# Adding five expert layers' sums to x inside those layers, with two reorderings elsewhere

## The chip, the cores and the metric

The kernel runs as one program on the 8 cores of a Trainium2 chip. Cores 0 to 3 work on one row of the input and cores 4 to 7 on the other; each core computes the whole layer chain for its row and stores a quarter of the last layer's output. The metric is the device time in microseconds of the slowest core. Engines are called PE (TensorE), DVE (VectorE), ACT (ScalarE), POOL (GpSimd) and SP (SyncE, which issues the DMAs here).

## What is computed

x has 1024 tokens of 128 features for each core. Twelve half layers are added to it, each on a layer norm of x:

```python
x = x + 0.5 * ffn(norm(x));      x = x + retention(norm(x));  x = x + 0.5 * ffn(norm(x))
x = x + 0.5 * moe1(norm(x));     x = x + window(norm(x));     x = x + 0.5 * moe1(norm(x))
x = x + 0.5 * moe2(norm(x));     x = x + gated(norm(x));      x = x + 0.5 * moe2(norm(x))
x = x + 0.5 * choice(norm(x));   x = x + feature(norm(x));    x = x + 0.5 * choice(norm(x))
# moe: out = sum over 8 experts e of weight[token, e] * (hidden_e(norm(x)) @ down_e)
```

moe1 and moe2 choose two experts for a token; choice lets each expert choose its tokens. The norms' weight and bias are one and zero.

## The kernel before

**Stages.** Each half layer is a stage with programs for the five engines, closed by a barrier of all engines (`Stage.__exit__`, L74). Ahead of each stage runs a norm stage. Before a stage or norm begins, `Stage.__enter__` counts the semaphores used since the last clearing; above 88 it clears them, with one more barrier (L69). x lies in SBUF by tokens (`x_residual`, 8 tiles of 128 tokens).

**Full norm** (`norm_stage`, L121 to L251). PE turns the layer's sums `y_features` from features to tokens, two tiles (a pair) at a time. DVE adds a pair to x (L171), takes statistics of its two tiles (L177) and gathers them into moments (L183). ACT takes the root (L222), DVE the reciprocal (L190) and the shift (L196); ACT and POOL normalise a tile each (L228, L249); PE turns the result back and ACT and DVE copy it to `xn_features` (L233, L201). The four pairs are pipelined. SP issues the next stage's first loads; the stage ends only when the issues are done and its own loads (`loads`, not `ahead`) have landed.

**Short norm** (`normalise_stage`, L253 to L320). It is used where the stage before has already added to x and left `moments_of_x`: one root for all tiles (L306), one reciprocal (L292), one shift (L294), then eight tiles over three engines and eight turns. Before, it serves the layers that follow the attentions.

**Expert stages.** `split_experts_stage` (moe1), `gated_experts_stage` (moe2) and `choice_experts_stage` (the first choice layer) run over 8 experts, two groups of 512 tokens, and chunks of 128 hidden features (4 in moe1 and choice, 2 in moe2). In PE's loop over k, `ups(k)` makes a chunk and `down_product(k - 3)` uses the chunk three steps earlier. An expert's sum for one group is a step, 16 in all. DVE multiplies a step by the tokens' weights into one of two buffers `scaled` (L1369, L846, L1108), and POOL adds it to `y_features` (L1424, L903, L1156). The steps 14 and 15 come last. Step 15 is scaled by DVE after the very last down product, and DVE adds it itself (L1375, L852, L1114).

**Retention** (`retention_attention`, L1645). PE makes queries, keys and token-wise keys and values for group 0 and then group 1; ACT rounds and masks the queries and copies the values (`take_values`, L1807); DVE makes `k_decayed` pair by pair (`take_keys`, L1835). Then a loop over 8 tiles: PE's scores of the tile after, the state's update, the output from the state, and the values; DVE multiplies the scores by the decay (`probs`, L1867), then makes `fresh` (L1871) and the new state (L1874).

**Last choice layer** (`own_choice_stage`, L1439). DVE searches each expert's threshold in 8 rounds; a round opens with a comparison over all tokens (L479), PE sums it over partitions (`sum_round`, L485), and DVE closes it (L491, L492). After the rounds `keep_own` makes the weights (last instruction L539). PE has 16 chunks k of ups and downs among which the rounds' sums are placed by hand, and at its end turns the weights. Only then does DVE weigh 16 tiles into the output (L1609), which SP stores.

Of the kernel before, what the change touches and what calls it, by code (L numbers as in the profile page):

```python
# [17 lines left out]
P = 128  # L18
# [13 lines left out]
E = 8  # L32
# [595 lines left out]

def matrix_loads(chip, raw_up, up_names, raw_down, down_name):
# [19 lines left out]
def gated_experts_stage(chip, name, norm, mode, router_name, hidden_dim, up_names, down_name):  # L649
# [9 lines left out]
    with Stage(chip, name) as st:  # L659
# [34 lines left out]
        stashed, scaled_done, added, y_zeroed = st.sem("stashed"), st.sem("scaled_done"), st.sem("added"), st.sem("y_zeroed")  # L694
        block = st.block()
# [49 lines left out]
        def _(pe):  # L745
# [90 lines left out]
        def _(dve):  # L836
            def scale(step):
# [26 lines left out]
            for j in range(LAST):  # L864
# [19 lines left out]
                for step in scales_at(j):  # L884
                    scale(step)

        @block.gpsimd
        def _(pool):
# [25 lines left out]
            for j in range(LAST):  # L914
# [3 lines left out]
                for step in scales_at(j):  # L918
                    if step != scale_order[-1]:
                        add(step)  # L920


def choice_experts_stage(chip, name, norm, router_name, hidden_dim, up_name, down_name):
# [12 lines left out]
    with Stage(chip, name) as st:  # L936
# [28 lines left out]
        stashed, scaled_done, added, y_zeroed = st.sem("stashed"), st.sem("scaled_done"), st.sem("added"), st.sem("y_zeroed")  # L965
        block = st.block()
# [42 lines left out]
        def _(pe):  # L1009
# [34 lines left out]
            for k in range(CHUNKS + AHEAD):  # L1044
# [4 lines left out]
                if k in ROUND_AT:  # L1049
                    sum_round(pe, ROUND_AT.index(k))  # L1050
                if k >= AHEAD:
                    down_product(k - AHEAD)

# [43 lines left out]
        def _(dve):  # L1097
            def scale(step):
# [11 lines left out]
                if step == STEPS - 1:  # L1110
                    y = chip.yT[:, cols_of(g)]
                    dve.wait_ge(scaled_done, STEPS)
                    dve.wait_ge(added, STEPS - 1)
                    dve.tensor_tensor(y, y, scaled[:, step % 2, :], ALU.add)  # L1114
# [16 lines left out]
            for j in range(FIRST_PARTED, CHUNKS + AHEAD):  # L1131
# [4 lines left out]
                if j in SCALE_AT:  # L1136
                    scale(SCALE_AT.index(j))

        @block.gpsimd
        def _(pool):  # L1140
# [29 lines left out]
            for step in range(SOON, STEPS - 1):  # L1170
# [3 lines left out]
def split_experts_stage(chip, name, norm, mode, router_name, hidden_dim, up_names, down_name):  # L1174
# [9 lines left out]
    with Stage(chip, name) as st:  # L1184
# [32 lines left out]
        stashed, scaled_done, added, y_zeroed = st.sem("stashed"), st.sem("scaled_done"), st.sem("added"), st.sem("y_zeroed")  # L1217
        block = st.block()
# [49 lines left out]
        def _(pe):  # L1268
# [32 lines left out]
            for k in range(CHUNKS + AHEAD):  # L1301
# [3 lines left out]
                if k < CHUNKS:  # L1305
                    ups(k)
                if k >= AHEAD:
                    down_product(k - AHEAD)

# [44 lines left out]
        def _(dve):  # L1354
# [5 lines left out]
            def scale(step):  # L1360
# [10 lines left out]
                if n == STEPS - 1:  # L1371
                    y = chip.yT[:, cols_of(g)]
                    dve.wait_ge(scaled_done, STEPS)
                    dve.wait_ge(added, STEPS - 1)
                    dve.tensor_tensor(y, y, scaled[:, n % 2, :], ALU.add)  # L1375
# [11 lines left out]
            for j in range(LAST):  # L1387
# [16 lines left out]
                for step in scales_at(j):  # L1404
                    scale(step)

        @block.gpsimd
        def _(pool):
# [21 lines left out]
            for j in range(LAST):  # L1430
# [3 lines left out]
                for step in scales_at(j):  # L1434
                    if step != scale_order[-1]:
# [3 lines left out]
def own_choice_stage(chip, name, norm, router_name, hidden_dim, up_name, down_name):  # L1439
# [7 lines left out]
    with Stage(chip, name) as st:  # L1447
# [33 lines left out]
        SUM_AT = [0, 1, 2, 4, 5, 6, 8, 9]  # L1481
# [34 lines left out]
        def _(pe):  # L1516
# [43 lines left out]
            pe.wait_ge(picked, 1)  # L1560
            for t in range(OWN_TILES):
                mm = nc_t(pe, weights_by_token[:, t, :], weights_picked[:, t * P:(t + 1) * P], chip)
            mm.then_inc(weights_turned, 1)
# [81 lines left out]
def retention_attention(chip, norm):  # L1645
# [5 lines left out]
    with Stage(chip, "retention") as st:  # L1651
# [81 lines left out]
        def _(pe):  # L1733
# [74 lines left out]

# [1642 lines left out]
```

## Time and profile before

| what | us |
|---|---|
| median of 3 runs | 1282.57 (1279.84 to 1285.96) |
| the profiled execution's own time | 1269.78 |
| its span on the slowest core (6) | 1268.0 |
| spans of the eight cores | 1258.5 to 1268.0 |
| PE, DVE, ACT, POOL busy, share of the span | 89%, 65%, 52%, 26% |

Times in rows are microseconds from the span's start on core 6. A row of the timeline has start, length, engine with line, operation, what it writes and reads, a count, and in brackets the idle time before it and what ended that. A merged row spans its instructions from the first start to the last end.

### The profile page before, as it was taken

Reading aid. Unit: us, or ns where it says so; the run is one execution under the profiler, and the core shown is the slowest. Engines: PE = TensorE matmul, PEld = TensorE weight load, DVE = VectorE, ACT = ScalarE, POOL = GpSimd, SP = SyncE. Lnnn points to the kernel's source line nnn. Section 1 sums busy time; section 2 is a strip of 40 time slices with the busy share of each in tenths; the row PEclk is TensorE's granted clock in tenths of the full one; section 3 lists DMA queues with packets and bytes.
Section 4 is the critical chain, followed back from the end, with each engine's and each line's share of the span. In section 5 each row is a group of like instructions: output and inputs, shape, how many; then the busy total and the mean of one; then the engine's idle time right before and its main releaser. Section 6 shows DMA issues by size and latency. Waiting matters only on the chain. (4 is left out here: it accounts for less than half of the span.)

```text
span 1268.0 us, 19434 instructions; the slowest of 8 cores (1258.5 to 1268.0 us)
## 1 busy us (share of the span) xinstructions
PE 1129.3 (89%) x6870; PEld 866.7 (68%) x6870; DVE 821.7 (65%) x1797; ACT 659.5 (52%) x1339; POOL 328.1 (26%) x320
## 2 busy tenths in 40 slices
PE   6768999978879999799799999799799979999977
PEld 2444788845657878677577777677566758899866
DVE  2673789858987798757554434457655967555456
ACT  3415666558986665565563232375456768411132
POOL 0201245330003353127331221126413633200020
PEclk9787999978998999899799899889799989999969
DMA  1103700030008200160400000060303020000040
GB/s 42 46 18 103 230 1 1 1 92 2 3 14 235 86 1 1 34 201 1 135 10 2 3 3 3 14 217 4 102 34 134 1 75 1 1 1 2 1 136 5
DMA packets 34798, 63.26 MB, mean 50 GB/s; under 512 B 6590, under 2 KB 16802, under 8 KB 34380
## 3 DMA queue, kind: packets, MB, share of 16 engines
q1 hardware_dynamic: 34702, 62.02, 16.0%
q8 instruction: 55, 0.90, 0.3%
q14 instruction: 41, 0.34, 0.1%
HBM read 61.45 MB, written 0.56 MB: 49 GB/s over the span
## 5 line engine op out<-in xcount | busy, mean ns | idle before, releaser
L1634 PE MATMUL banks<-moe_a_xn_high,moe_a_w_up_high 128*128 128x512 f32 x256 | 124.2, 485 | 0.0
L1635 PE MATMUL banks<-moe_a_xn_low,moe_a_w_up_high 128*128 128x512 f32 x256 | 102.6, 401 | 0.0
L1636 PE MATMUL banks<-moe_a_xn_high,moe_a_w_up_low 128*128 128x512 f32 x256 | 102.5, 400 | 0.0
L1634 PE MATMUL banks<-moe_b_xn_high,moe_b_w_up_high 128*128 128x512 f32 x192 | 83.0, 432 | 0.7 <-DVE moe_b_xn_low L860 0.6
L1635 PE MATMUL banks<-moe_b_xn_low,moe_b_w_up_high 128*128 128x512 f32 x192 | 76.7, 400 | 0.0
L1636 PE MATMUL banks<-moe_b_xn_high,moe_b_w_up_low 128*128 128x512 f32 x192 | 76.4, 398 | 0.0
L319 POOL TENSOR_SCALAR norm_xn<-x_residual,norm_rstd,norm_shift 128x128 f32<-128x128 f32 x8 | 4.0, 509 | 264.4 <-DVE norm_shift L294 264.4
L324 PE MATMUL banks<-ident,norm_xn 128*128 128x128 f32 x96 | 29.1, 433 | 45.4 <-ACT norm_xn L228 30.5
L1634 PEld LDWEIGHTS banks<-moe_a_xn_high,moe_a_w_up_high 128*128 128x128 f32 x256 | 49.8, 195 | 21.1 <-issue 12.2
L1635 PEld LDWEIGHTS banks<-moe_a_xn_low,moe_a_w_up_high 128*128 128x128 f32 x256 | 49.8, 195 | 21.0 <-issue 12.5
L2112 ACT ACTIVATE window_expd<-window_biased,window_low 128x256 f32<-128x256 f32 (+1 forms) x128 | 61.9, 490 | 4.3 <-DVE window_low L2155 4.3
L1341 ACT ACTIVATE moe_a_silu<-banks 128x512 f32<-128x512 f32 x64 | 38.2, 598 | 46.3 <-PE banks L1636 46.3
L1341 ACT ACTIVATE moe_b_silu<-banks 128x512 f32<-128x512 f32 x64 | 38.2, 598 | 46.3 <-PE banks L1636 46.3
L1357 DVE TENSOR_TENSOR moe_a_hidden_low<-moe_a_full,moe_a_hidden_high 128x512 fp32r<-128x512 f32 x64 | 59.8, 936 | 0.0
L1357 DVE TENSOR_TENSOR moe_b_hidden_low<-moe_b_full,moe_b_hidden_high 128x512 fp32r<-128x512 f32 x64 | 59.8, 936 | 0.0
L1392 DVE TENSOR_TENSOR moe_b_full<-moe_b_silu,banks 128x512 f32<-128x512 f32 x64 | 43.8, 684 | 22.4 <-ACT moe_b_silu L1341 21.3
L1392 DVE TENSOR_TENSOR moe_a_full<-moe_a_silu,banks 128x512 f32<-128x512 f32 x64 | 43.8, 684 | 22.2 <-ACT moe_a_silu L1341 21.2
L1636 PEld LDWEIGHTS banks<-moe_a_xn_high,moe_a_w_up_low 128*128 128x128 f32 x256 | 49.6, 194 | 11.0
L1082 ACT ACTIVATE moe_a_hidden<-banks 128x512 f32<-128x512 f32 x64 | 38.1, 597 | 32.8 <-PE banks L1636 31.2
L324 PEld LDWEIGHTS banks<-ident,norm_xn 128*128 128x128 f32 x96 | 15.1, 202 | 57.6 <-ACT norm_xn L228 41.8
L2889 POOL TENSOR_TENSOR gla_square<-gla_square 128x512 f32<-128x512 f32 (+2 forms) x24 | 19.7, 819 | 121.9 <-ACT gla_square L2816 120.7
L2155 DVE CUSTOM_DVE_ANT_0 window_biased<-banks,window_slope 128x256 f32<-128x256 f32 (+1 forms) x128 | 44.5, 404 | 3.2 <-PE banks L2033 3.0
(556 smaller groups left out, 3224.4 us busy)
## 6 DMA issues: line engine op xcount, KB each, us to landing
moe_a_weight<-weights_by_expert SPq DMA_DIRECT2D x24, 512.0 KB, 9.4
moe_b_weight<-weights_by_expert SPq DMA_DIRECT2D x16, 512.0 KB, 9.6
moe_a_raw_up<-in_moe_up SPq DMA_DIRECT2D x2, 1024.0 KB, 11.2
moe_a_raw_down<-in_moe_down SPq DMA_DIRECT2D x2, 1024.0 KB, 13.3
window_slope<-in_win_slope SPq DMA_DIRECT2D x1, 2048.0 KB, 10.2
moe_b_raw_up<-in_moe_up SPq DMA_DIRECT2D x2, 1024.0 KB, 11.7
moe_b_raw_down<-in_moe_down SPq DMA_DIRECT2D x2, 1024.0 KB, 13.5
moe_a_raw_up<-in_moe_up SPq DMA_DIRECT2D x3, 512.0 KB, 6.7
```

The lines of the kernel that those rows point to most:

```text
L319: pool.tensor_scalar(xn[:, t, :], chip.x[:, t, :], rstd[:, t:t + 1], shift[:, t:t + 1], ALU.mult, ALU.add).then_inc(ready["pool"], 1)
L324: return pe.transpose(out, in_, chip.ident[0:in_.shape[0], 0:in_.shape[0]])
L1082: act.activation(hidden[:, j % HB, :], up_bank(j), ACT.Gelu).then_inc(hidden_done, 1)
L1341: act.activation(silu[:, j % AHEAD, :], up_bank(j, 0), ACT.Silu).then_inc(silu_done, 1)
L1357: dve.tensor_tensor(hidden[1][:, k % HB, :], full[:, k % AHEAD, :], hidden[0][:, k % HB, :].bitcast(F32), ALU.subtract).then_inc(hidden_do ...
L1392: dve.tensor_tensor(full[:, j % AHEAD, :], silu[:, j % AHEAD, :], up_bank(j, 1), ALU.mult).then_inc(full_done, 1)
L1634: pe.matmul(out, w_high, x_high, start=first, stop=False)
L1635: pe.matmul(out, w_high, x_low, start=False, stop=False)
L1636: return pe.matmul(out, w_low, x_high, start=False, stop=last)
L2112: act.activation(expd[s % 2][:, h, blocks_of(n), :], biased[s % 2][:, h, blocks_of(n), :], ACT.Exp, bias=low[:, s % 2, h:h + 1], scale=-1. ...
L2155: last = dve.tensor_tensor_reduce(biased[s % 2][:, h, blocks_of(n), :].rearrange("p a j -> p (a j)"), scores_at(s)[:, h], slope[:, r, h, b ...
L2889: pool.tensor_tensor(square[:, 0:left_over, :], square[:, 0:left_over, :], square[:, left_over:2 * left_over, :], ALU.add).then_inc(square ...
```

## The change

It does four things. First, the five stages moe1 (both), moe2 (both) and the first choice layer get `residual_programs`: in the stage's tail PE turns the sums by matrix products with the identity, four products for each group from `y_features` and four from the still separate last step of that group (`scaled`), both into the same bank. DVE then adds each pair to x, takes statistics and moments. The last steps 14 and 15 are no longer added to `y_features`. Second, the norms of window, moe2 a, gated, choice and feature become short norms. Third, in retention the values of group 1 are taken before the high mask of group 1, and `take_keys` of pairs 2 and 3 moves behind the first tile's `probs`; PE waits for all keys and values behind `scores(1)` and no longer before. Fourth, in the last layer the rounds' sums come every third piece (ups or downs), and the weights are turned before the last down product. Each expert stage also has three more semaphores, and a short norm has 8 where a full one has 11.

```diff
+    def turn_sums(pe, g):
+        pe.wait_ge(added, STEPS - GROUPS - 1 + g)
+        for q in pairs_of(g):
+            for half in range(2):
+                t = 2 * q + half
+                pe.matmul(turned(q, half), chip.yT[:, t * P:(t + 1) * P], chip.ident[:, :], start=(half == 0), stop=False,
+                          skip_group_check=True)
+    def turn_last(pe, g):
+        pe.wait_ge(scaled_done, STEPS - GROUPS + 1 + g)
...
+            turn.then_inc(y_turned, 1)
+    def add_to_x(dve, g):
+        for q in pairs_of(g):
+            own = chip.x[:, 2 * q:2 * q + 2, :].rearrange("p t d -> p (t d)")
+            dve.wait_ge(y_turned, q + 1)
+            dve.scalar_tensor_tensor(own, chip.psum[:, bank_of(q), 0:2 * P], 0.5, own, ALU.mult, ALU.add).then_inc(x_added, 1)
+            dve.wait_ge(x_added, q + 1)
+            for t in range(2 * q, 2 * q + 2):
+                last = dve.bn_stats(stats[:, t, :], chip.x[:, t, :])
+            last.then_inc(stats_done, 1)
+            dve.wait_ge(stats_done, q + 1)
+            for t in range(2 * q, 2 * q + 2):
+                dve.bn_aggr(chip.moments[:, t, :], stats[:, t, :])
...
+        TURN_FIRST = CHUNKS + (1 if NC == 4 else 2)
...
+                if k == TURN_FIRST:
+                    pe.wait_ge(hidden_done, CHUNKS - 2)
+                    turn_sums(pe, 0)
+                    turn_last(pe, 0)
                 if k >= AHEAD:
                     down_product(k - AHEAD)
+            turn_sums(pe, 1)
+            turn_last(pe, 1)
...
-                if n == STEPS - 1:
-                    y = chip.yT[:, cols_of(g)]
-                    dve.wait_ge(scaled_done, STEPS)
-                    dve.wait_ge(added, STEPS - 1)
-                    dve.tensor_tensor(y, y, scaled[:, n % 2, :], ALU.add)
...
                 for step in scales_at(j):
                     scale(step)
+                if j == CHUNKS:
+                    add_to_x(dve, 0)
+            add_to_x(dve, 1)
...
                 for step in scales_at(j):
-                    if step != scale_order[-1]:
+                    if scale_order.index(step) < STEPS - GROUPS:
                         add(step)
...
+            def sum_between(piece):
+                if piece % SUM_EVERY == 0 and piece // SUM_EVERY < ROUNDS:
+                    sum_round(pe, piece // SUM_EVERY)
             for k in range(STEPS):
-                if k in SUM_AT:
-                    sum_round(pe, SUM_AT.index(k))
+                sum_between(2 * k)
                 if k + 2 < STEPS:
                     ups(k + 2)
+                sum_between(2 * k + 1)
+                if k == STEPS - 1:
+                    pe.wait_ge(picked, 1)
+                    for t in range(OWN_TILES):
+                        mm = nc_t(pe, weights_by_token[:, t, :], weights_picked[:, t * P:(t + 1) * P], chip)
+                    mm.then_inc(weights_turned, 1)
                 down_product(k)
...
             scores(0)
             pe.wait_ge(k_low, GROUPS)
-            pe.wait_ge(k_ready, PAIRS)
-            pe.wait_ge(v_ready, TILES)
             for n in range(TILES):
                 if n < LAST_TILE:
                     scores(n + 1)
+                    if n == 0:
+                        pe.wait_ge(k_ready, PAIRS)
+                        pe.wait_ge(v_ready, TILES)
...
+                if n == 0:
+                    for q in range(PAIRS // GROUPS, PAIRS):
+                        take_keys(q)
...
-            scale = ADDED if n in (1, 4, 7, 10) else 1.0 if n % 3 == 1 else 0.5
+            scale = ADDED if n in (1, 3, 4, 5, 6, 7, 8, 9, 10) else 1.0 if n % 3 == 1 else 0.5
```

In the choice stage the first turns and `add_to_x(0)` stand at CHUNKS + 1, one step before scaling step 15; in the split and gated stages `add_to_x(0)` stands at CHUNKS, two steps before it.

## Rows read from the trace of the kernel before

**Rows 1.** The page's first part: busy time of each engine, share, instructions.
```profile
PE 1129.3 (89%) x6870; PEld 866.7 (68%) x6870; DVE 821.7 (65%) x1797; ACT 659.5 (52%) x1339; POOL 328.1 (26%) x320
```

**Rows 2.** Timeline: end of the second moe1 stage, its full norm, next stage's first work.
```profile
525.50 0.69 DVE L1369 TENSOR_TENSOR moe_b_scaled<-banks,moe_b_weight 128x512 f32<-128x512 f32 x1 [1.20 <-issue]
526.23 0.69 DVE L1375 TENSOR_TENSOR y_features<-y_features,moe_b_scaled 128x512 f32<-128x512 f32 x1
527.18 1.28 ACT L222 ACT_TABLE_LOAD   x1 [3.91 <-PEq L74]
...
534.92 0.30 ACT L802 CAST moe_a_w_down_high<-moe_a_raw_down 128x128 fp32r<-128x128 f32 x1 [0.27 <-PEq L74]
```

**Rows 3.** Timeline: the short norm ahead of the second moe1 stage.
```profile
376.82 1.28 ACT L306 ACT_TABLE_LOAD   x1 [3.45 <-PEq L74]
...
378.12 0.30 ACT L306 ACTIVATE norm_std<-moments_of_x,eps 128x8 f32<-128x8 f32 x1
...
382.02 0.78 PE L446 MATMUL banks<-moe_b_wr,xn_features 128*128 128x8 f32 x3 [0.76 <-PEq L74]
382.22 0.62 ACT L1319 CAST moe_b_w_up_high<-moe_b_raw_up 128x512 fp32r<-128x512 f32 x1 [0.98 <-DMA moe_b_raw_down<-in_moe_down]
```

**Rows 4.** Timeline: retention's end, first and last of four pairs added to x.
```profile
84.61 0.42 DVE L1902 TENSOR_TENSOR x_residual<-banks,x_residual 128x256 f32<-128x256 f32 x1 [0.34 <-PE banks L1799]
...
87.98 0.39 DVE L1902 TENSOR_TENSOR x_residual<-banks,x_residual 128x256 f32<-128x256 f32 x1
```

**Rows 5.** Timeline: turn to add in a full norm; 16 records of f32 products.
```profile
527.22 1.07 PE L324 MATMUL banks<-ident,y_features 128*128 128x128 f32 x8 [1.81 <-PEq L74]
527.67 0.42 DVE L171 SCALAR_TENSOR_TENSOR x_residual<-banks,x_residual 128x256 f32<-128x256 f32 x1 [0.75 <-PE banks L324]
...
634.13 1.92 PE L2412 MATMUL banks<-gla_sums,gla_chunks_g 128*16 128x128 f32 x16
```

**Rows 6.** Timeline: end of the first moe2 stage.
```profile
610.11 0.68 DVE L846 TENSOR_TENSOR moe_a_scaled<-banks,moe_a_weight 128x512 f32<-128x512 f32 x1
...
612.24 0.69 DVE L852 TENSOR_TENSOR y_features<-y_features,moe_a_scaled 128x512 f32<-128x512 f32 x1 [0.24 <-POOL y_features L903]
```

**Rows 7.** Timeline: the last down product of the first choice stage.
```profile
1017.59 1.02 PE L1034 MATMUL banks<-moe_a_hidden,moe_a_raw_down 128*128 128x512 f32 x2
```

**Rows 8.** Window's full norm: last load issued (timeline), SP's wait (waits: us, times, longest), next stage.
```profile
269.43 0.44 SPq L148 DMA_DIRECT2D window_bo<-in_win_bo  x1
...
SPq L74 <- DMA window_is_low<-in_is_low: 2.6, 1, 2.6
...
272.85 1.28 ACT L2123 ACT_TABLE_LOAD   x1 [0.27 <-PEq L74]
```

**Rows 9.** Timeline: first and last load that SP issues in the gated norm; a later wait.
```profile
614.38 0.33 SPq L146 DMA_DIRECT2D gla_wd<-in_gla_wd  x1
...
619.43 0.65 SPq L148 DMA_DIRECT2D gla_wo<-in_gla_wo  x1
...
633.64 0.21 DVE L2615 CAST gla_chunks_halves_of<-gla_chunks_halves_raw 4x128 fp32r<-4x128 f32 x1 [2.29 <-DMA gla_fills_marks_raw<-in_gla_marks]
```

**Rows 10.** The semaphore clearing's barrier by its line: count, ns min/median/max, first and last start.
```profile
L69 SPq DRAIN  x4: 7/7/7, 263.9 to 1208.9; - x4
```

**Rows 11.** Timeline: retention, the first two tiles' scores and probs.
```profile
49.96 2.48 DVE L1867 TENSOR_TENSOR retention_probs<-banks,retention_decay 128x512 f32<-128x512 f32 x4
51.38 0.80 PE L1749 MATMUL banks<-retention_q_masked_high,retention_k_high 32*128 32x512 f32 x4 [2.96 <-DVE retention_probs L1867]
...
54.58 2.48 DVE L1867 TENSOR_TENSOR retention_probs<-banks,retention_decay 128x512 f32<-128x512 f32 x4
```

**Rows 12.** Timeline: last layer, the eighth round's sum, the weights, the weighing.
```profile
1248.64 0.38 PE L485 MATMUL banks<-moe_b_enough,moe_b_same_row 128*128 128x1 f32 x2 [0.38 <-DVE moe_b_enough L481]
...
1257.24 0.41 DVE L539 TENSOR_TENSOR moe_b_weights_picked<-moe_b_rows_own,moe_b_above_own 8x256 f32<-8x256 f32 x1
...
1261.52 4.22 DVE L1609 SCALAR_TENSOR_TENSOR moe_b_x_own<-banks,moe_b_half_weights,moe_b_x_own 128x128 f32<-128x128 f32 x16
```

More of the change, by code:

```diff
@@ L626, in router_programs, with residual_programs, pairs_of, turned @@
             last_trial_rows, pick_rows, keep_own)), (combT, comb_copied)
+def residual_programs(chip, st, scaled, added, scaled_done, bank_of):
+    stats = st.sb("stats", [P, TILES, 6])
+    y_turned, x_added, stats_done = st.sem("y_turned"), st.sem("x_added"), st.sem("stats_done")
+    STEPS = E * GROUPS
+    def pairs_of(g):
+        return range(g * PAIRS // GROUPS, (g + 1) * PAIRS // GROUPS)
+    def turned(q, half):
+        return chip.psum[:, bank_of(q), half * P:(half + 1) * P]
+    def turn_sums(pe, g):
[8 more added lines that the diff above has]
+        for q in pairs_of(g):
+            for half in range(2):
+                t = 2 * q + half - g * TILES // GROUPS
+                turn = pe.matmul(turned(q, half), scaled[:, g, t * P:(t + 1) * P], chip.ident[:, :], start=False, stop=(half == 1),
+                                 skip_group_check=True)
+            turn.then_inc(y_turned, 1)
+    def add_to_x(dve, g):
+        for q in pairs_of(g):
+            own = chip.x[:, 2 * q:2 * q + 2, :].rearrange("p t d -> p (t d)")
[8 more added lines that the diff above has]
+                dve.bn_aggr(chip.moments[:, t, :], stats[:, t, :])
+    return turn_sums, turn_last, add_to_x
 def matrix_loads(chip, raw_up, up_names, raw_down, down_name):
@@ L965, in choice_experts_stage @@
         stashed, scaled_done, added, y_zeroed = st.sem("stashed"), st.sem("scaled_done"), st.sem("added"), st.sem("y_zeroed")
+        turn_sums, turn_last, add_to_x = residual_programs(chip, st, scaled, added, scaled_done, lambda q: (6, 7, 3, 1)[q])
         block = st.block()
@@ L1137, in _ @@
                     scale(SCALE_AT.index(j))
+                if j == CHUNKS + 1:
+                    add_to_x(dve, 0)
+            add_to_x(dve, 1)
         @block.gpsimd
@@ L1169, in _ @@
             lows(E - 1)
-            for step in range(SOON, STEPS - 1):
+            for step in range(SOON, STEPS - GROUPS):
                 add(step)
@@ L1217, in split_experts_stage, with residual_bank @@
         stashed, scaled_done, added, y_zeroed = st.sem("stashed"), st.sem("scaled_done"), st.sem("added"), st.sem("y_zeroed")
+        TURN_FIRST = CHUNKS + (1 if NC == 4 else 2)
+        def residual_bank(q):
+            return 2 * place_of(CHUNKS - 3 + q // 2) + q % 2
+        turn_sums, turn_last, add_to_x = residual_programs(chip, st, scaled, added, scaled_done, residual_bank)
         block = st.block()
@@ L1405, in _ @@
                     scale(step)
+                if j == CHUNKS:
+                    add_to_x(dve, 0)
+            add_to_x(dve, 1)
         @block.gpsimd
@@ L1559, in _ @@
             turn_product(E - 1)
[L1560 to L1563, printed above, removed]
         @block.scalar
@@ L1807, in take_values, with mask_high @@
                 act.copy(own_values(t), token_bank(t // 2)[:, t % 2, 1].rearrange("p (r h e) -> p r h e", r=ROWS, e=DH0)).then_inc(v_ready, 1)
+            def mask_high(g):
+                for s in range(SLOTS):
+                    act.activation(q_masked[0][:, s, cols_of(g)], q_parts[0][:, cols_of(g)].bitcast(F32), ACT.Copy,
+                                   scale=own_slot[:, s:s + 1]).then_inc(masked_high, 1)
             for g in range(GROUPS):
```

38 lines of the change are left out of this document (21 added, 17 removed).

## The prediction

> **What bounds the kernel now.** I read the page's first part, then the timelines around every stage's end. PE is busy for 89% of the span [rows 1], so a change that adds no long product can only win or lose where PE has nothing dense to do: at the ends of stages, in the norms and at the few waits in a stage. The expert stages' middles are untouched by the diff. A stage's end is one serial chain, because every engine meets at the barrier. In a split stage DVE idles 1.20 us, scales step 15 when the last down product is through (525.50), adds it (to 526.92), and the norm opens 0.26 us later; the next stage's first work comes at 534.92, so a full norm costs 7.74 [rows 2]. The short norm costs 382.02 - 376.82 = 5.20, of which 1.28 is a table load that nothing covers there and that the full norm hides [rows 3]. So an exchange gives back 2.54, not the four pairs' whole time. The question is what the same four pairs cost in the tail.
>
> **Prices used.** A pair added, with statistics and moments, written as in the new `add_to_x`, takes (87.98 - 84.61) / 3 = 1.12 us of DVE [rows 4]. From the first of eight turns to DVE's add are 0.45 us. An f32 product of 128 columns is two records; 16 records take 1.92, so 0.24 a product and 1.9 us for a group's eight, while a transpose takes half [rows 5]. From the end of scaling step 15 to the first add of the second group I take 0.75: 0.45 for two transposes, 0.24 because these are two products, and a little for the wait (bounds 0.5 and 1.2, the latter with PE at its low clock).
>
> **Tail of a split stage, twice.** DVE is free at 524.30 (its idle before 525.50). Now come two pairs, 2.24, to 526.5; scaling follows at 526.5 and no longer at 525.50; the add of 0.69 falls away; then 0.75 for the turn and 2.24 for two pairs. The end moves from 526.92 to 530.2, +3.3 [rows 2, 4, 5]. PE's eight products of the first group (1.9) stand ahead of the last two downs, where PE waits for DVE about as long as DVE idles later (1.2); they put the last down back by some 0.5, which the pairs cover. POOL no longer adds step 14 beside DVE's last subtractions, which I value at 0.1. I take +3.2 each, +6.4. Queued behind the new waits on DVE is only the scaling of step 15, and PE's turns of group 1 wait for that.
>
> **Tail of a gated stage, twice.** Here the first group's last step is scaled only at 610.11 to 610.79, the last down stands on PE behind the turns that wait for it, and the old end is 612.24 + 0.69 = 612.93 [rows 6]. The first pair can start at 610.79 + 0.75 = 611.5 and two end at 613.75; scaling 0.69 to 614.45; turn 0.75; two pairs to 617.45. That is +4.5 each, +9.0. The last down (put back to about 612.7) hides under the two pairs.
>
> **Tail of the choice stage, once.** The last product ended at 1018.61 [rows 7], and scaling and add made 1020.07. The turns (1.9) go between the last downs, about 1.4 ahead of 1018.3, so the last product ends near 1020.5. DVE's first pairs end at 1020.75, scaling at 1021.45, turn 1022.2, two pairs 1024.45: +4.4. Tails together +19.8, bounds +11.3 (all of the first group's work covered: only 0.75 + 2.24 less the old add, 2.26 each) and +23.
>
> **Norms.** Moe2 a, choice and feature: 2.54 each, -7.6. Window: SP's issues end at 269.87 and it then waits 2.6 for its last own load, to about 272.4; the stage opens at 272.85 [rows 8]. The load was issued from the norm's start, so the short norm ends no earlier than that: -0.1. Gated: SP issues eleven loads, from 614.38 to 620.08, 5.7 us, and with 0.4 for the barrier the norm takes 6.1 where it took 8.0: -1.9 [rows 9]. But DVE waits there 2.29 at 633.64 for loads that share the DMA engines with 2.5 MB issued before. If these land as late as now, relative to the norm's start, DVE's wait grows by what PE gained. I take half, +1.0, bounds 0 and 1.9. Choice: the nearest case, the short norm before moe1, shows ACT waiting 0.98 for the first matrices [rows 3]; PE's logits cover most of it, +0.2, bounds 0 and 1.0. Norms together -8.4.
>
> **Semaphores.** By the code, used since the last clearing when the last layer begins: before 11 + 35 in the choice stage and 44 in the feature stage, 90, above 88, so it clears. Now 8 + 38 and 41, 87: it doesn't. The same count puts the other three clearings where they were, and it gives the four drains that the trace shows [rows 10]. A clearing costs the difference between the gap with one, 612.93 to 614.38, 1.45, and the gap without, 0.26 [rows 2, 6, 9]: -1.2. Nothing hides it.
>
> **Retention.** The first tile's scores end on PE at 51.38 - 2.96 = 48.42, but DVE starts `probs` at 49.96, since it stood behind values and keys of group 1 [rows 11]. Now it starts at 48.5. The two pairs of keys (0.76 together, by the wait they made) come behind it and PE's update waits for them; `fresh` and state follow, and the second `probs` starts about 53.0 and not 54.58: -1.6. ACT's masks are moved back by a microsecond, needed only for tile 4. Bounds 0 (the keys' place behind `probs` eats it) and -2.3 (PE's pause of 2.96 shrinks and its clock stays high).
>
> **Last layer.** The eighth sum comes at 1248.64 and the weights are ready at 1257.65 [rows 12], 9.0 later, DVE's own chain. Three pieces (0.86 each) for a round are about one DVE round when PE is fast, and a little more when slow at the start; I get the eighth sum at 1248.8, no change. But PE now turns the weights as soon as they are there, waiting ahead of the last down, and DVE weighs from 1257.8 + 0.6 = 1258.4 and not from 1261.52: -3.1. The last down and two turns (1.8 us) hide under the 4.22 us of weighing; without that cover they would cost it. Bounds -1.0 and -3.6.
>
> **Sum.** 19.8 - 8.4 - 1.2 - 1.6 - 3.1 = +5.5. The profiled execution took 1269.78, so 1275.3 by its own time. The median of the runs, 1282.57, lies 12.8 above that execution; moved by the same amount it gives 1288.1.
>
> **The rivals.** First, faster: the first group's work in the tail is wholly covered, in all five. For it speaks that DVE and PE both idle near the last downs; against it that DVE's idle is 1.2 and its new work 2.24. Then the tails are +11.3 and the sum is -3.0: 1279.6; it decides from the point at which two pairs end before the last product. Second, slower: transfers and no longer arithmetic set where stages open, at their upper bounds, gated +0.9, choice +0.8, and 0.5 in feature, whose wide matrices arrive during the norm. SP's waits speak for it [rows 8, 9]; sum +7.7, 1290.3. Third, the reorderings do not do what they say, because in retention the keys become the late input and in the last layer the rounds go three slow pieces apart: 0 and -1.0 in place of -4.7, sum +9.2, 1291.8. Fourth, a table load in the short norm is followed by an emptying of ACT as long as the load. Five times 1.28 is 6.4, sum +11.9, 1294.5. Against it: the root starts at 378.12, 0.02 after the load's end [rows 3].
> The Trainium skill, ScalarE: Activation LUTs, section "What ACT_TABLE_LOAD costs", gives about 1.28 us for the load and about 1.38 for a drain at every switch. Its load agrees with the row; its drain does not show there behind the load. Added in five norms it would be an estimate of 6.9 us.
>
> **How the numbers follow.** Forecast 0.50 (1285 to 1291), faster rival 0.20, transfers 0.13, reorderings 0.10, table 0.02, other 0.05, mostly a shorter tail. About 0.5%, 6.4 us, is what a measurement of this kernel can tell from no change: the bounds are 1276.2 and 1289.0. Above 1289.0 lie a quarter of the forecast and the three slower rivals, 0.38; below 1276.2 the faster rival's far end, 0.09; between them 0.53. The range runs from 1277 to 1294; the likeliest case's own is 1285 to 1291.
>
> **What would show it.** In the profile after: two pairs ahead of scaling step 15 and two after it, split tail 3.2 longer, gated 4.5, choice 4.4; five norms with a root for 8 tiles, the window's still ended by a load's landing; three clearings and not four; the second `probs` 4.5 after the first, which starts 1.5 sooner; weighing 0.7 after the weights. It is wrong if pairs take other than 1.12, if scaling isn't delayed by them, or if the low clock lasts longer or shorter after the new norms, which I hold for even.

## The result and the profile after

The ratio of the runs after to the runs before is 1.0077, 95% interval 1.0054 to 1.0099: slower by 0.8%, some 9.9 us on 1284.5. The medians of this comparison are 1287.36 after and 1284.48 before (18 runs each, slow ones among them, where the ratio goes by the fast runs alone). The forecast was 1288.1 and a change within 0.5%: the time lies in the range, the change doesn't.

The profiled execution of the changed kernel took 1286.38 us. Its cores, from the view that lists them (span, mean granted TensorE clock):

```profile
core 0: 1266.7 us, clock 0.930
core 1: 1271.6 us, clock 0.929
core 2: 1270.8 us, clock 0.925
core 3: 1267.9 us, clock 0.932
core 4: 1261.1 us, clock 0.933
core 5: 1270.0 us, clock 0.928
core 6: 1282.3 us, clock 0.907
core 7: 1284.6 us, clock 0.906
```

Before, the eight cores had 1258.5 to 1268.0 us and clocks of 0.918 to 0.929. Now six cores have a mean of 1268.0, where the eight of before have 1262.4: +5.6. Cores 6 and 7 stand some 15 us above that, and the slowest core is the metric. The table by windows of core 7 and then of core 4 (us, busy time and count of PE, PEld, DVE, ACT and POOL, then the granted clock, DMA share and GB/s) shows what those two have:

```profile
310.00:320.00 10.00, 9.46 (x115) 6.78 (x114) 9.23 (x42) 10.00 (x38) 0.00 (x0) 0.81 0.01 2
430.00:440.00 10.00, 10.00 (x40) 8.29 (x39) 5.94 (x9) 5.98 (x12) 4.29 (x3) 0.81 0.00 0
450.00:460.00 10.00, 9.81 (x44) 7.83 (x43) 9.85 (x12) 5.72 (x10) 6.95 (x5) 1.00 0.00 1
```

```profile
310.00:320.00 10.00, 8.55 (x118) 6.10 (x115) 9.78 (x46) 10.00 (x37) 0.00 (x0) 1.00 0.01 2
```

On cores 6 and 7 the granted clock never passes 0.81 from 280 to 443 us, the window stage and the first third of moe1_b, while PE is busy nearly all of the time. This is called a stretch at 0.81 below. On the other six cores the clock stands at 1.00 there, outside pieces at 0.50 around the norm and early in the window stage, which the two have as well. The Trainium skill, TensorE: Matmul & The Clock Gate, section "Seeing it yourself", has this level: a peak-current limit that takes a whole die to 13/16 once three of its cores run dense matmuls. The level agrees (0.81). The extent doesn't here: cores 4 and 5 of the same die keep 1.00, and the stretch ends while the load goes on (PE is busy for 9.81 of the 10 us from 450).

The rest is read on core 4, which has no such stretch. The page's first part, for [rows 1]:

```profile
PE 1125.0 (89%) x6990; PEld 873.6 (69%) x6990; DVE 824.6 (65%) x1787; ACT 651.1 (52%) x1309; POOL 318.5 (25%) x305
```

The tail of the second moe1 stage, timeline of DVE with ACT's table load, for [rows 2]:

```profile
519.54 0.42 DVE L663 SCALAR_TENSOR_TENSOR x_residual<-banks,x_residual 128x256 f32<-128x256 f32 x1
...
521.80 0.66 DVE L1441 TENSOR_TENSOR moe_b_scaled<-banks,moe_b_weight 128x512 f32<-128x512 f32 x1
523.26 0.42 DVE L663 SCALAR_TENSOR_TENSOR x_residual<-banks,x_residual 128x256 f32<-128x256 f32 x1 [0.81 <-PE banks L655]
...
525.35 0.25 DVE L670 BATCH_NORM_AGGREGATE moments_of_x<-moe_b_stats 128x2 f32<-128x6 f32 x2
525.87 1.28 ACT L306 ACT_TABLE_LOAD   x1 [7.06 <-PEq L74]
527.16 0.30 ACT L306 ACTIVATE norm_std<-moments_of_x,eps 128x8 f32<-128x8 f32 x1
```

Two pairs stand ahead of the scaling and two behind it. The turn costs 0.81 of idle DVE. The table load of 1.28 is uncovered, and the root starts 0.01 after its end.

The tail of the first moe2 stage and of the first choice stage, timeline of DVE, for [rows 6, 7]:

```profile
606.28 0.68 DVE L904 TENSOR_TENSOR moe_a_scaled<-banks,moe_a_weight 128x512 f32<-128x512 f32 x1
607.77 0.42 DVE L663 SCALAR_TENSOR_TENSOR x_residual<-banks,x_residual 128x256 f32<-128x256 f32 x1 [0.81 <-PE banks L655]
...
610.03 0.66 DVE L904 TENSOR_TENSOR moe_a_scaled<-banks,moe_a_weight 128x512 f32<-128x512 f32 x1
611.49 0.42 DVE L663 SCALAR_TENSOR_TENSOR x_residual<-banks,x_residual 128x256 f32<-128x256 f32 x1 [0.81 <-PE banks L655]
...
613.59 0.25 DVE L670 BATCH_NORM_AGGREGATE moments_of_x<-moe_a_stats 128x2 f32<-128x6 f32 x2
...
1016.28 0.42 DVE L663 SCALAR_TENSOR_TENSOR x_residual<-banks,x_residual 128x256 f32<-128x256 f32 x1 [1.71 <-PE banks L655]
...
1018.54 0.66 DVE L1170 TENSOR_TENSOR moe_a_scaled<-banks,moe_a_weight 128x512 f32<-128x512 f32 x1
1020.01 0.42 DVE L663 SCALAR_TENSOR_TENSOR x_residual<-banks,x_residual 128x256 f32<-128x256 f32 x1 [0.81 <-PE banks L655]
```

In the gated stage the end comes 6.88 after the first group's scaling is through (606.96 to 613.84), before it came 2.14 after.

For [rows 8 to 10]: SP's wait in the window norm (waits: us, times, longest) and the stage's opening; gated norm, SP's first and last load and the next stage's first product; DVE's wait for the marks; the clearing's barrier (count, ns, first and last start):

```profile
SPq L74 <- DMA window_is_low<-in_is_low: 1.2, 1, 1.2
...
272.67 1.28 ACT L2207 ACT_TABLE_LOAD   x1 [1.71 <-PEq L74]
...
615.30 0.33 SPq L274 DMA_DIRECT2D gla_wd<-in_gla_wd  x1
...
620.95 0.64 SPq L276 DMA_DIRECT2D gla_wo<-in_gla_wo  x1
...
622.08 0.58 PE L2607 MATMUL banks<-gla_wd,xn_features 128*128 128x16 f32 x2 [2.33 <-PEq L74]
...
DVE gla_chunks_halves_of L2699 <- DMA gla_fills_marks_raw<-in_gla_marks: 3.5, 1, 3.5
...
L69 SPq DRAIN  x3: 7/7/7, 265.3 to 904.2; - x3
```

Three clearings, as counted. SP issues for 6.3 us in the gated norm. The wait for the marks is 4.6 in the mean of the eight cores (3.5 to 5.7), where it was 2.7 (1.0 to 3.9); in the repeat below it is 3.8 (1.9 to 5.3).

Retention's first tiles and the last layer, timeline, for [rows 11, 12]:

```profile
48.49 2.48 DVE L1948 TENSOR_TENSOR retention_probs<-banks,retention_decay 128x512 f32<-128x512 f32 x4 [1.07 <-PE banks L1824]
50.89 0.75 DVE L1916 TENSOR_TENSOR retention_k_decayed<-banks,retention_k_decay 128x256 f32<-128x256 f32 x2
...
52.82 2.48 DVE L1948 TENSOR_TENSOR retention_probs<-banks,retention_decay 128x512 f32<-128x512 f32 x4
...
1245.10 0.28 PE L485 MATMUL banks<-moe_b_enough,moe_b_same_row 128*128 128x1 f32 x2
...
1253.60 0.41 DVE L539 TENSOR_TENSOR moe_b_weights_picked<-moe_b_rows_own,moe_b_above_own 8x256 f32<-8x256 f32 x1
1254.60 4.23 DVE L1684 SCALAR_TENSOR_TENSOR moe_b_x_own<-banks,moe_b_half_weights,moe_b_x_own 128x128 f32<-128x128 f32 x16
```

The first `probs` starts 1.47 sooner than before, the second 4.33 after the first, and weighing 0.59 after the weights.

**By stage.** A stage is taken from its first product to DVE's last work in it, with the adds and moments of the new tails (the last layer to the end of the span), and a norm from there to the next stage's first product. Means are over the cores without a 0.81 stretch in that stage: up to 16 of two executions after (the second is the repeat below), 8 before.

| Term | Predicted | Before | After | Measured |
|---|---|---|---|---|
| tail moe1_a, moe1_b | +3.2 each | 144.00, 145.22 | 147.31, 148.51 | +3.3, +3.3 |
| tail moe2_a, moe2_b | +4.5 each | 78.06, 78.30 | 83.02, 82.90 | +5.0, +4.6 |
| tail first choice stage | +4.4 | 107.94 | 112.45 | +4.5 |
| norm window | -0.1 | 9.21 | 8.19 | -1.0 |
| norm moe2_a | -2.54 | 8.02 | 5.46 | -2.6 |
| norm gated | -1.9 | 9.47 | 8.07 | -1.4 |
| norm choice | -2.54 | 9.54 | 6.78 | -2.8 |
| norm feature | -2.54 | 10.19 | 8.02 | -2.2 |
| gated stage (marks) | +1.0 | 195.64 | 197.33 | +1.7 |
| feature stage's opening | 0 | 177.68 | 178.37 | +0.7 |
| choice start | +0.2 | in its tail | | |
| clearing (last norm) | -1.2 | 6.67 | 5.60 | -1.1 |
| retention | -1.6 | 50.83 | 49.25 | -1.6 |
| last layer | -3.1 | 51.69 | 48.04 | -3.7 |
| sum | +5.5 | | | +6.7 |

The parts that the change leaves alone add 0.7, most of it in the second ffn stage (23.84 to 24.29) and in the window stage (101.68 to 101.92).

### The profile page after: what moved, and what is told of

Same layout as the page of the kernel before. It is cut to its first block and busy times, and to the rows that moved or that the text cites. A ratio compares the mean times of both kernels' runs of the same rounds, so it can differ in the third digit from the quotient of the medians.

```text
span 1284.6 us, 19600 instructions; the slowest of 8 cores (1261.1 to 1284.6 us)
## 1 busy us (share of the span) xinstructions
PE 1150.3 (90%) x6990; PEld 892.5 (69%) x6990; DVE 824.3 (64%) x1787; ACT 651.7 (51%) x1309; POOL 317.3 (25%) x305
## 5 line engine op out<-in xcount | busy, mean ns | idle before, releaser
L319 POOL TENSOR_SCALAR norm_xn<-x_residual,norm_rstd,norm_shift 128x128 f32<-128x128 f32 x18 | 9.0, 507 | 338.4 <-DVE norm_shift L294 338.4
L324 PE MATMUL banks<-ident,norm_xn 128*128 128x128 f32 x96 | 25.4, 427 | 57.0 <-DVE norm_xn L298 41.0
## 6 DMA issues: line engine op xcount, KB each, us to landing
moe_b_weight<-weights_by_expert SPq DMA_DIRECT2D x16, 512.0 KB, 10.2
moe_a_raw_down<-in_moe_down SPq DMA_DIRECT2D x2, 1024.0 KB, 13.9
window_slope<-in_win_slope SPq DMA_DIRECT2D x1, 2048.0 KB, 10.4
```

Of the source, the lines that this page charges most:

```text
L324: return pe.transpose(out, in_, chip.ident[0:in_.shape[0], 0:in_.shape[0]])
```

## The experiments

Theory 1: on a core without a 0.81 stretch the sum of the parts holds. Theory 2: the stretch comes with either kernel and sets a run's time; 2a, that it comes from the short window norm; 2b, that it comes whatever the norm is. Theory 3, formed after the first two groups of experiments, is about a second stretch. Each run lists span and mean granted clock of every core. "Undisturbed" below is a core whose mean clock is above 0.918; in the profiled executions these have no stretch at 0.81, those from 0.896 to 0.918 one (but core 4 of the kernel before, at 0.918, has none), and those from 0.878 to 0.896, called the lower class, two. Cores below 0.878 are left aside. The kernel before, run beside all of these (98 runs), has 298 undisturbed cores with a mean of 1262.4; its four groups give 1262.6, 1262.3, 1262.4 and 1262.2, so such a mean is steady to some tenths there; with 15 to 50 cores I take it to 1 us.

**The parts apart.** `e1`: the changed kernel with retention and the last layer as before. Two pieces of the edit against the changed kernel:

```diff
+            pe.wait_ge(k_ready, PAIRS)
+            pe.wait_ge(v_ready, TILES)
             for n in range(TILES):
                 if n < LAST_TILE:
                     scores(n + 1)
-                    if n == 0:
-                        pe.wait_ge(k_ready, PAIRS)
-                        pe.wait_ge(v_ready, TILES)
...
             for k in range(STEPS):
-                sum_between(2 * k)
+                if k in SUM_AT:
+                    sum_round(pe, SUM_AT.index(k))
```

> Only the five tails and short norms, with retention and the last layer as before. Theory 1 (the sum of the prediction holds for a core whose granted clock never stands at 0.81): tails +19.8, norms -8.4, clearing -1.2, so +10.2 on such a core against before, mean near 1272.6 where before's eight cores have 1262.4. Theory 2 (what the sum left out is a stretch of 160 us at a granted clock of 0.81, which costs the core that has it about 15 us and so sets the run's time): some cores of most runs show a mean clock near 0.907 and stand 12 to 16 us above the others; the run's ratio to before is 1.008 to 1.014. Rival: there is no such stretch here, the run stays at 1.008 and all cores have a mean clock over 0.92.

Measured: 40 undisturbed cores, mean 1273.9, +11.5, for the +10.2 of Theory 1. Ratio of the runs 1.0028 (0.9975 to 1.0082), below the 1.008 that was expected.

`e2`: the kernel before with those two alone. From its edit against the kernel before:

```diff
-        SUM_AT = [0, 1, 2, 4, 5, 6, 8, 9]
+        SUM_EVERY = 3
...
             scores(0)
             pe.wait_ge(k_low, GROUPS)
-            pe.wait_ge(k_ready, PAIRS)
-            pe.wait_ge(v_ready, TILES)
```

> Only retention's and the last layer's reordering, the tails and norms as before. Theory 1: -1.6 and -3.1, -4.7 on a core without a 0.81 stretch; by the rows of the changed kernel -1.4 and -3.9, -5.3: mean core near 1257.5, ratio 0.996. Theory 2a (the stretch comes from the short window norm): no core has it here, and the ratio falls below 0.993, since the kernel before has it in some runs. Theory 2b (it comes whatever the norm is): it appears in as many cores as in the kernel before, and the ratio is 0.996. Rival: the reorderings do nothing, 1.000.

Measured: 28 undisturbed cores, mean 1257.9, -4.5; ratio 0.9973 (0.9927 to 1.0019). With `e1` that makes +7.0: the parts add up.

`e3` and `e4`: the kernel before with the split stages' tails and short norms alone, and with the gated stages' alone.

```diff
-            scale = ADDED if n in (1, 4, 7, 10) else 1.0 if n % 3 == 1 else 0.5
+            scale = ADDED if n in (1, 3, 4, 5, 7, 10) else 1.0 if n % 3 == 1 else 0.5
```
```diff
+            scale = ADDED if n in (1, 4, 6, 7, 8, 10) else 1.0 if n % 3 == 1 else 0.5
```

> Only the two split stages with their tails and the short norms behind them (window and first moe2). Prediction's terms: 2 x 3.2 - 0.1 - 2.54 = +3.8 on a core without the stretch, ratio 1.003. By the rows of the changed kernel the stage with its norm is +2.3 and +1.6, +3.9. Theory 2a: the 0.81 stretch, which began 8 us after the window stage's opening in the changed kernel, shows in about as many cores as there, ratio 1.006 or more. Theory 2b: as many as in the kernel before, ratio 1.003.

> Only the two gated stages with their tails and the short norms behind them (gated attention and choice). Prediction's terms: 2 x 4.5 - 1.9 + 1.0 - 2.54 + 0.2 = +5.8 on a core without the stretch, ratio 1.0045; by the rows of the changed kernel +3.7, +1.6 (the marks) and +1.7, +7.0, ratio 1.0055. Theory 2a (short window norm makes the stretch): as few or fewer cores with it as in the kernel before. Theory 2b: no difference in their number.

Measured: +2.8 (44 cores, 1265.2) and +6.2 (48 cores, 1268.6), against +3.8 and +5.8 predicted; what is left of +11.5 for the choice stage with the clearing is +2.5 (by stage +1.9: 4.5, -2.2, 0.7 and -1.1). None of the exchanges pays for itself. Ratios: 0.9987 (0.9944 to 1.003) and 1.0089 (0.9945 to 1.0233). The first says "no slower" of a kernel whose undisturbed cores are slower by 2.8.

Stretches at 0.81 appear in all four profiled executions, also in `e2` with its full window norm, always on both cores of a pair (0 and 1, 2 and 3, ...) at once. They begin at 44 to 49 us (retention), at 130 to 131 (moe1_a), at 283 to 293 (window) and once at 859 (moe2_b). So 2a falls: the short window norm doesn't make them.

**The changed kernel again**, beside the kernel before in another comparison.

> The changed kernel as it is, for the cores of its runs beside those of the kernel before on one chip. Theory 1: the undisturbed cores (mean granted clock over 0.918) differ by the sum of the parts, which the four kernels with parts of the change gave as +11.3 and -4.7, so +6.6: about 1269.2 against 1262.6. Theory 2: the 0.81 stretches come with either kernel as often, so the share of cores with a mean clock under 0.918 is 0.5 to 0.65 for both, and a core that has one stands 12 to 18 us above the others. Rival: the change makes such stretches more frequent; then its share is over 0.75 or the kernel before's under 0.4.

Measured: 36 undisturbed cores, mean 1269.7; together with the 68 of the first comparison (1269.3) +7.1. But the ratio of the runs is 0.9986 (0.996 to 1.0012): the same two kernels, and no loss. Cores at 0.918 or below are as frequent in both, 68 of 104 here and 151 of 224 of the kernel before beside it, so the rival falls and so far Theory 2 holds. What differs is how many have a second stretch. By the lowest mean clock among a run's cores:

| Kernel | Runs with all cores over 0.896, one below 0.918 | Median | Cores from 0.878 to 0.896 |
|---|---|---|---|
| before, all four groups | 17 | 1281.2 | 203 of 784 |
| after, first comparison | 16 | 1287.0 | 0 of 144 |
| after again | 8 | 1287.6 | 4 of 104 |

Compared at the same kind of slowest core the change costs +5.8 and +6.4, near the undisturbed cores' +7.1. But a quarter of the cores before are in the lower class, mean 1287.2, and hardly any after. In this comparison that hides the 7 us. For the first one no core list of the kernel before is at hand; its runs begin at 1273.1, below all of the changed kernel's (1285.3). The four groups of the kernel before come from three chips, with shares of 0.22 to 0.32 in the lower class; which chip the first comparison ran on isn't known here, so a difference between chips stays a rival for what it has beyond +7.

**The table load.** One Sqrt of a column at the end of ScalarE's program in five kinds of stage:

```diff
+def table_ahead(act, chip):
+    act.activation(chip.spare[:, :], chip.eps[:, 0:1], ACT.Sqrt, bias=chip.eps[:, 0:1])
```

> The changed kernel with one Sqrt of a single column at the end of ScalarE's program in the split, gated, choice, window and feature stages, so that the table is loaded while ScalarE has nothing to do. Theory 1 (the load stands on the path of the short norm, 1.28 each, where nothing else binds): -1.28 ahead of moe1_b, moe2_a, moe2_b's choice stage, feature attention and the last layer, and nothing ahead of window and gated attention, whose norm ends with a load's landing or SP's last issue: -6.4 at most, -5.5 with what the first matrices take back. Undisturbed cores near 1263.8. Rival 1: all seven gain, -9.0. Rival 2: the first loads of each stage bind as soon as the norm is shorter, under -2.

Measured: 28 undisturbed cores, mean 1268.1, -1.3 against the changed kernel; ratio 1.0054 (1.0009 to 1.01) to before. Timeline of ACT on core 3 at the window stage's end, and ACT's wait at moe1_b's opening on core 4:

```profile
375.02 1.28 ACT L325 ACT_TABLE_LOAD   x1
...
378.47 0.30 ACT L307 ACTIVATE norm_std<-moments_of_x,eps 128x8 f32<-128x8 f32 x1 [1.86 <-PEq L75]
```

```profile
ACT moe_b_w_up_high L1398 <- DMA moe_b_raw_down<-in_moe_down: 3.6, 1, 3.6
```

The load is out of the norm. The norms got shorter by 1.05, 0.7, 0.9, 0.4 and 0.4, 3.4 in all, and moe1_b's stage longer by 1.2 and the last layer by 0.9. In moe1_b it is ACT's wait for the first matrices, 2.5 in the mean of the eight cores of the changed kernel (1.0 to 3.1) and 3.6 here (2.7 to 4.1). Rival 2 holds: -1.3, not -6.4. The arithmetic of these norms hardly matters, since the landing of the next stage's loads comes next.

**Gated attention's loads.** causal, norm_w and wo issued behind reach, halves and marks:

```diff
-             [(raw[n], chip.dram["gla_" + n], arrived[n]) for n in raw] + [(*load, rest_in) for load in rest])
...
+             [(raw[n], chip.dram["gla_" + n], arrived[n]) for n in raw])
...
+            for buf, array in rest[2]:
+                sp.dma_start(buf, array).then_inc(rest[0], 16)
```

> The changed kernel with gated attention's three last loads (causal, norm_w, wo) issued behind reach, halves and marks instead of ahead of the norm's end. Theory 1 (SP's issues set the end of the gated norm, and the marks' landing the wait of VectorE): the norm gets down to its own 5.2 + 1.2 of clearing, -1.6, and VectorE's wait for the marks, 3.5 now, falls by the 2.5 us of issues taken out and the 0.5 MB fewer: together -3 to -5 on an undisturbed core. Rival: the marks' wait covers work that is late anyway (the gates' product on TensorE), and only the -1.6 or less shows.

Measured: norm 6.8 in place of 8.1, -1.3; DVE's wait for the marks 2.7 in the mean of eight cores in place of 4.2 in that of the changed kernel's sixteen, core 3's:

```profile
DVE gla_chunks_halves_of L2701 <- DMA gla_fills_marks_raw<-in_gla_marks: 2.4, 1, 2.4
```

The stage is shorter by 0.7 only: of 1.5 less wait 0.7 arrive, so part of the wait covers work that is late anyway, as the rival says. 38 undisturbed cores, mean 1268.8, -0.7, about as far from the 2.0 by stage as such a mean can be off; ratio 1.0006 (0.9966 to 1.0046). My -3 to -5 was wrong: it took the whole wait for path.

**The second stretch.** `e8`: the kernel before, with only moe1_a's new tail and the short window norm. `e9`: the changed kernel, with these two as before. In `e8`:

```diff
+    stage = split_experts_added_stage if name == "moe1_a" else split_experts_stage
```

> The kernel before with the new tail in the first moe1 stage alone and the short norm ahead of window attention. Theory 1 (stage rows): tail +3.3, norm -1.1, so +2.2 on an undisturbed core, near 1264.7. Theory 3 (it is this stage's new tail and norm that keep a core from a second 0.81 stretch in the window stage after one in retention): cores with a mean clock of 0.878 to 0.896 fall from the 0.27 of the kernel before to under 0.08, and the time of the run, set by its slowest core, falls by some us although the undisturbed core is slower: ratio 0.994 to 1.0. Rival: their share stays at 0.2 to 0.3 and the ratio is 1.002.

> The changed kernel with the old tail in the first moe1 stage and the full norm ahead of window attention. Theory 1: -2.2 against the changed kernel on an undisturbed core, near 1267.2. Theory 3: the share of cores with a mean clock of 0.878 to 0.896 is 0.19 to 0.3 again, and the run's ratio to before is 1.002 to 1.006. Rival: their share stays under 0.08 as in the changed kernel, ratio 0.998 or less.

Measured for `e8`: 15 undisturbed cores, mean 1265.2, +2.8; no core of 56 from 0.878 to 0.896, where the kernel before beside it has 39 of 144; ratio 0.9946 (0.9912 to 0.998). The kernel is slower by 2.8 where nothing disturbs it, and its runs are faster, as Theory 3 has it. For `e9`: 38 undisturbed cores, mean 1266.8, -2.6 against after; 10 of 104 in the lower class; ratio 0.9997 (0.9926 to 1.0068). Core 4 of its profiled execution, by windows, has the two stretches of the theory:

```profile
60.00:70.00 10.00, 7.78 (x134) 5.55 (x136) 8.93 (x19) 0.80 (x3) 0.00 (x0) 0.81 0.01 2
210.00:220.00 10.00, 10.00 (x45) 8.29 (x45) 9.60 (x14) 6.89 (x13) 3.38 (x3) 1.00 0.00 0
330.00:340.00 10.00, 9.13 (x113) 6.45 (x112) 9.18 (x42) 9.47 (x36) 0.00 (x0) 0.81 0.01 3
460.00:470.00 10.00, 9.80 (x44) 7.84 (x43) 9.85 (x12) 5.40 (x10) 6.94 (x6) 1.00 0.00 1
```

In retention and again in the window stage, with 1.00 between. No core of a profiled execution with moe1_a's new tail has both of these. But 10 of 104 is neither the 0.19 to 0.3 of the theory nor the under 0.08 of the rival. Over all runs the lower class has these shares:

| moe1_a's tail | retention | kernels | Lower class |
|---|---|---|---|
| old | old | before, `e4` | 233 of 888 |
| old | reordered | `e2`, `e9`, `e10` | 34 of 272 |
| new | either | after twice, `e1`, `e3`, `e6`, `e7`, `e8`, `e11`, `e12` | 44 of 880 |

So retention's reordering goes with fewer second stretches too. That moe1_a's new tail with its short norm goes with few of them is what `e8` and the last line show; why, and why retention's reordering does half of it, stays open.

**A version that beats both.** `e10`: `e2` with `e7`'s loads; `e11`: `e10` with moe1_a's new tail.

> The kernel before with the two reorderings, and with gated attention's three last loads issued behind reach, halves and marks. Theory 1: reorderings -4.7 on an undisturbed core, the loads -0.7 to -2.3 (VectorE's wait for the marks was 2.29): near 1256.5. Theory 3: share of cores with a mean clock of 0.878 to 0.896 is 0.19 to 0.3; ratio to before 0.993 to 0.997. Rival for the loads: nothing, 1257.9.

> The same, with the new tail and short norm of the first moe1 stage as well. Theory 1: +2.2 against that kernel on an undisturbed core, near 1258.7. Theory 3: the share of cores with a mean clock of 0.878 to 0.896 is under 0.08, so the run is faster than that kernel's, ratio to before 0.990 to 0.995. Rival: the share is as in that kernel and the run is 2 us slower than it.

Measured: `e10` 18 undisturbed cores, mean 1256.1, -6.3 against before, ratio 0.9889 (0.9806 to 0.9972), 4 of 64 cores in the lower class. `e11` 31 undisturbed cores, mean 1259.1, -3.3, ratio 0.9878 (0.9837 to 0.992), 2 of 64. Both are faster than the kernel before, and their undisturbed cores are 13.4 and 10.4 below the changed kernel's; no comparison has them beside it. For `e10` Theory 3 misses: its 4 of 64 are under the 0.19 that it asked for, and its ratio lies below the expected 0.993. Which of the two is better these 8 runs each don't tell: `e10` has the lower undisturbed core.

**The chain of the tail.** Step 15 scaled between the first group's two pairs:

```diff
-        for q in pairs_of(g):
+        if g == 1:
+            add_pairs(dve, (1,))
+        add_pairs(dve, pairs_of(g) if g == 1 else (0,))
```

> The changed kernel with step 15 scaled between the two pairs of the first group and no longer behind them, so that its turn on TensorE (VectorE idles 0.81 for it at every tail) is covered by the second pair. Theory 1 (a tail ends with VectorE's chain: two pairs, scaling, 0.81 of turn, two pairs): in a gated stage, where the last down product is through as the first pair ends, the tail is 0.75 shorter, from about 83.0 to 82.3 us of stage. In the split and choice stages the last down product comes 0.7 to 0.9 behind the first pair, VectorE waits for it instead, and nothing changes: within 0.2. In all -1.5 on an undisturbed core. Rival 1 (the turn is covered anyway): 0 in all five. Rival 2 (all five gain the 0.81): -4.0.

Measured: gated stages 82.26 and 82.17 in place of 83.02 and 82.90, -0.75 and -0.7; choice 112.43 in place of 112.45; split 147.28 and 148.09 in place of 147.31 and 148.51, of which the 0.4 lies within the cores' spread (147.0 to 150.4). Core 3's timeline in moe2_a:

```profile
608.75 0.69 DVE L909 TENSOR_TENSOR moe_a_scaled<-banks,moe_a_weight 128x512 f32<-128x512 f32 x1
609.36 0.41 DVE L668 SCALAR_TENSOR_TENSOR x_residual<-banks,x_residual 128x256 f32<-128x256 f32 x1
...
612.56 0.25 DVE L675 BATCH_NORM_AGGREGATE moments_of_x<-moe_a_stats 128x2 f32<-128x6 f32 x2
```

The idle 0.81 behind the scaling is gone, and scaling and pairs run without a gap. Theory 1 of this run holds: the gated tail ends with DVE's chain, and in the others the last down product takes the place of the idle (VectorE waits for it 0.77 in the choice stage of core 3 and 0.67 in moe1_b of core 4). 50 undisturbed cores, mean 1267.1, -2.4 against after, for -1.5; ratio to before 1.0035 (0.9972 to 1.0097).

## Why the prediction was right and wrong

**What bounds a stage's end: right.** One chain of DVE, five times; in the gated stages `e12` moves its end by the very idle that it covers. In the split and choice stages the last down product stands right behind that chain.

**Tails: right in mechanism, +20.7 for +19.8.** The turn is 0.81 and not 0.75 each time, and a gated stage has two; why moe2_a has 5.0 where moe2_b has 4.6 is not shown. Scaling in the split stage was held up by the pairs as forecast. The first rival (wholly covered, +11.3) falls with the rows of the tails.

**Norms: the sizes moved between places.** The exchange gave 2.6, 2.8 and 2.2 where 2.54 was taken. The window norm gave 1.0 and not 0.1: the step "SP's issues end at 269.87 and it then waits 2.6 ... the short norm ends no earlier than that" took one core's landing for all. That core had the longest; the eight waits of before are 0.5 to 2.6. The gated norm gave 1.4 and not 1.9; SP's issues took 6.3 on core 4, where 5.7 was taken. "I take half, +1.0" for the marks was mis-sized: the stage is longer by 1.7, near the upper bound of 1.9. The feature stage's +0.7 was in the second rival and not in the forecast. So the openings took 2.4 where I had 1.2. That rival's sum, +7.7, was nearer to the undisturbed core's +7.1 than the forecast's +5.5: what it says, that transfers set the openings, is what `e6` shows for moe1_b and `e7` in part for the gated stage. Its +0.8 in the choice stage did not come: tail and start together took 4.5, for 4.6 in the forecast.

**Clearing, retention, last layer: right**, -1.1, -1.6 and -3.7 for -1.2, -1.6 and -3.1. The third rival falls: `e2` gives -4.5. The last layer was read on a core with a stage of 52.6, where the mean of eight is 51.7.

**Table load followed by an emptying: no.** The root starts 0.01 after the load's end here, 0.02 there [rows 3]. So the fourth rival falls. The drain of the Trainium skill, ScalarE: Activation LUTs, section "What ACT_TABLE_LOAD costs", doesn't show behind the load, and moving the load out of five norms is worth 1.3 in all (`e6`).

**The step that failed:** "The median of the runs, 1282.57, lies 12.8 above that execution; moved by the same amount it gives 1288.1." I took those 12.8 for a constant. They are about what a stretch at 0.81 does to the slowest core, 12 to 19 us by the place where it falls (12.4 over the window stage and moe1_b; moe1_a with its norm 172.0 in place of 153.4 in `e4`); the profiled execution had none, and the kernel's 17 runs with one on their slowest cores have a median of 1281.2. The change does not only add itself to the slowest core, it also goes with fewer cores that have two stretches. So the run's time moved by +9.9 in one comparison and by -1.8 in another, while undisturbed cores moved by +6.9 and +7.3. The arithmetic alone, short by 1.6 against the +7.1, would have ended just beyond the 6.4 us of the bound; the rest of the 9.9, some 2.8, I put down to this. That the first comparison had so many runs of the kernel before without a second stretch is argued from their times, not shown. That the median of 1287.36 came within 0.7 of 1288.1 is in part luck: the base of three runs lay 1.4 above those 1281.2, and the sum was too small by about as much.

I also held the low clock after the new norms for even. The time at 0.50 was nearly that: 14.9 us in the mean of the cores in the last layer (12.0 to 17.6) in place of 17.5, 13.9 in moe2_b with the norm behind it in place of 16.1, the others within 1.1.

## What to carry to other kernels

Before a single execution stands for a kernel on eight cores, read every core's span and mean clock: cores of one level of the clock compare to about 1 us here, the slowest core doesn't (+9.9 and -1.8 for the same two kernels). A wait or landing that a term rests on is read on all cores too. Moving a norm's adds into the tail of the stage before cost more than the shorter norm gave back in all three kinds of stage, since they queued on an engine that was the tail's chain already. Behind a short norm the next stage's loads were next: of 3.4 us taken out of five norms, 2.1 came back in two stages.

## What the runs showed of the hardware

The granted clock can stand at 0.81 for some 163 us (280 to 443 us on cores 6 and 7), but for the pieces at 0.50, on one pair of cores while the three other pairs have 1.00. It came in every profiled execution of these experiments, for 152 to 163 us, on one to four pairs, on both cores of a pair within 0.3 us by their own time, and began at four places of the kernel only (44 to 49, 130 to 131, 280 to 294 and 859 us); the profiled execution of the kernel before has none. It cost 6.7 us in the window stage (106.8 to 113.5 with its norm) and 5.7 in moe1_b (154.1 to 159.8), where PE is busy nearly all of the time.
